# Summing a token's eight expert rows by identity products on TensorE instead of additions on GpSimd

### Which function is being tuned?

```python
# out: one row for each pair (token, expert), already weighted in the kernel
y = (unsorted.reshape(T, 8, 256) * topk_w[..., None]).sum(axis=1)
x = x + y
# then: layernorm(x), in-projection to x_p and z, causal convolution of x_p
# with 4 taps, silu of both; z is stored for later
```

### Which lines change?

The three additions on GpSimd and their two semaphores go. TensorE waits for the load itself and, for each half of the width, multiplies the eight rows of a tile by the identity, one product after another into the same place in `ps_t`, which sums and transposes at once. Loads, ring, and the order of the other work are as before.

```diff
-        sum_step = s.sem("sum_step")
-        summed = s.sem("summed")
...
-                for i in range(TT):
-                    y = got[:, i % GOT]
-                    pool.wait_ge(gathered[i % GOT], 16 * (i // GOT + 1))
-                    pool.tensor_tensor(y[:, 0:4], y[:, 0:4], y[:, 4:8], ALU.add).then_inc(sum_step, 1)
-                    pool.wait_ge(sum_step, 2 * i + 1)
-                    pool.tensor_tensor(y[:, 0:2], y[:, 0:2], y[:, 2:4], ALU.add).then_inc(sum_step, 1)
-                    pool.wait_ge(sum_step, 2 * i + 2)
-                    pool.tensor_tensor(y[:, 0], y[:, 0], y[:, 1], ALU.add).then_inc(summed, 1)
...
                 def turn(c, a):
                     i = c * TPC + a
-                    pe.wait_ge(summed, i + 1)
+                    pe.wait_ge(gathered[i % GOT], 16 * (i // GOT + 1))
                     if i >= 2:
                         pe.wait_ge(added, i - 1)
                     for m in range(KD):
-                        mm = pe.transpose(ps_t[:, i % 2, m, 0:P], got[:, i % GOT, 0, m * P:(m + 1) * P], ident[:])
+                        for j in range(TOPK):
+                            mm = pe.matmul(ps_t[:, i % 2, m, 0:P], got[:, i % GOT, j, m * P:(m + 1) * P], ident[:], start=(j == 0),
+                                           stop=(j == TOPK - 1))
                     mm.then_inc(turned, 1)
```

### What does the profiler show before the change?

How to read it: one execution, slowest core, us unless ns; L and a number is a source line. 1 busy time by engine, 2 the same in 40 slices (tenths; PEclk the granted TensorE clock), 3 DMA queues, 4 the chain that set the end, 5 groups by cost and what they waited for, 6 DMA issues and landing times. The chain is left out here.

```text
span 4556.6 us, 60861 instructions
## 1 busy us (share of the span) xinstructions
PE 3871.7 (85%) x19750; PEld 1915.5 (42%) x19750; DVE 2989.7 (66%) x3739; ACT 2320.1 (51%) x4727; POOL 2262.3 (50%) x2624
## 2 busy tenths in 40 slices
PE   8799999999999999819999999666677777776799
PEld 2333333333333333208988888422223333232333
DVE  5577778788888888523433333354799999999322
ACT  4477777777777777703433333244444444443111
POOL 2444554443323123047777777653777777675000
PEclk8899999999999999959999999888899999998699
DMA  5533222221211221119999999543111111111000
GB/s 191 169 97 83 67 71 78 63 61 58 63 58 45 64 61 46 29 37 331 336 323 324 326 324 291 198 152 120 35 44 42 44 42 38 40 42 37 6 28 23
DMA packets 237729, 511.35 MB, mean 112 GB/s; under 512 B 48649, under 2 KB 114079, under 8 KB 231188
## 3 DMA queue, kind: packets, MB, share of 16 engines
q1 hardware_dynamic: 198372, 431.34, 30.1%
q0 software_dynamic: 39056, 76.24, 5.6%
HBM read 411.20 MB, written 104.60 MB: 113 GB/s over the span
## 5 line engine op out<-in xcount | busy, mean ns | idle before, releaser
L764 DVE TENSOR_REDUCE attn_part_max<-attn_score_q 128x2 f32<-128x1024 f32 (+1 forms) x1152 | 1297.7, 1162 | 305.1 <-PE attn_score_q L1007 202.6
L906 ACT ACTIVATE attn_prob<-attn_score 128x512 f32<-128x512 f32 (+3 forms) x2304 | 1158.2, 565 | 391.9 <-PE attn_score L1045 387.8
L1045 PE MATMUL attn_score<-attn_q_rows,attn_k_rows 99*128 99x512 bf16 (+3 forms) x2304 | 744.8, 364 | 4.1 <-ACT attn_prob L906 4.1
L1923 POOL TENSOR_TENSOR mb_gain<-mb_dtx,mb_b_row 128x2048 f32<-128x2048 f32 x128 | 579.2, 4525 | 274.9 <-DVE mb_h L1969 244.3
L1969 DVE TENSOR_TENSOR_SCAN mb_h<-mb_decay,mb_last,mb_gain 128x512 f32<-128x512 f32 x512 | 617.6, 1265 | 75.1 <-POOL mb_gain L1923 28.3
L1063 PE MATMUL attn_acc<-attn_prob,attn_v_all 128*32 128x512 f32 (+3 forms) x4608 | 624.1, 569 | 5.1 <-DVE attn_part_max L764 4.2
L1853 ACT ACTIVATE mb_decay<-mb_dt,mb_a_col 128x512 f32<-128x512 f32 x512 | 350.0, 686 | 418.4 <-DVE mb_h L1969 415.5
L1781 PE MATMUL mb_ps_y<-mb_ch,mb_ident 128*128 128x512 f32 x1024 | 543.4, 681 | 1.9 <-DVE mb_ch L1977 1.9
L1007 PE MATMUL attn_score_q<-attn_k_rows,attn_q_rows 96*128 96x512 bf16 x1792 | 534.5, 379 | 10.2 <-DVE attn_v_all L755 6.2
L1045 PEld LDWEIGHTS attn_score<-attn_q_rows,attn_k_rows 99*128 99x128 bf16 x2304 | 216.2, 96 | 649.7 <-ACT attn_prob L906 415.5
L1297 PE MATMUL exp_ps_h<-exp_x_k,exp_w_gu 128*128 128x128 f32 x3840 | 483.9, 276 | 3.5 <-DMA exp_w_dn<-in_down 3.4
(11 more groups left out here) (258 smaller groups left out, 4941.9 us busy)
## 6 DMA issues: line engine op xcount, KB each, us to landing
exp_w_gu<-in_gate_up SPq DMA_DIRECT2D x320, 512.0 KB
csin_got<-y_rows SPq DMA_DIRECT2D x32, 1024.0 KB
mb_b_row<-b_rows SPq DMA_DIRECT2D x128, 256.0 KB
exp_w_dn<-in_down SPq DMA_DIRECT2D x320, 64.0 KB
num_rows<-attn_acc_sb SPq DMA_DIRECT2D x128, 128.0 KB
attn_half<-num_rows SPq DMA_DIRECT2D x32, 512.0 KB, 5.5
qk_rows<-qkv_part SPq DMA_DIRECT2D x32, 384.0 KB
attn_q_rows<-qk_rows SPq DMA_DIRECT2D x128, 96.0 KB
```

Of the source, the lines that this page charges most:

```text
L764: dve.tensor_reduce(part_max[:, p % PART_RING, 2 * a:2 * a + 2, q:q + 1], score_q[:, item % 2, :, 0:width], AX_X, ALU.max).then_inc(max_ta ...
L906: act.activation(prob[:, s % 2, r, lo:CH], score[:, item % 3, lo:CH], ACT.Exp, scale=DH ** -0.5).then_inc(score_taken, 1)
L1045: pe.matmul(score[:, item % 3, lo:CH], k_rows[0:ROWS + 3, k0:k0 + P], q_rows[0:ROWS + 3, p % Q_RING, lo:CH], start=True, stop=True).then_i ...
L1923: pool.tensor_tensor(gain[:, g % 2], dtx[:, c % 2], b_row[:, g % RING, :].unsqueeze(1).to_broadcast([P, KI, CH]), ALU.mult).then_inc(gain_ ...
```

### How fast was the old version?

| | |
|---|---|
| time, median of 3 runs | 4558.0 us |
| profiled execution | 4558.36 us, span 4556.6 us |
| TensorE busy over the span | 3871.7 us (85%) |
| VectorE | 2989.7 us (66%) |
| ScalarE | 2320.1 us (51%) |
| GpSimd | 2262.3 us (50%) |
| first load of `csin_got` issued, last tile turned | 2893.7 us, 3125.3 us |

### What was predicted before the run?

TensorE's own work was taken to bound the expert sums stage: a chunk of 35.7 us against 30, about +40 us over seven chunks, plus a few at the start, about +43 us; predicted 4601 us, range 4578 to 4624 us.

### What happened to the run time?

About level: a run takes 0.34% more time than it did.

The change makes the kernel slower: 4576.04 us (median of 7 runs, 4569.08 to 4582.63) against 4560.13 us for the kernel before (7 runs). The ratio is 1.0034, with a 95% interval of 1.0024 to 1.0044. That is +16 us. The forecast was +43 us, 4601 us with 4578 to 4624 us as the range: the direction was right, the size was not, and the time lies just outside the range.

The account below looks back on a forecast made before the run.

Parts of the forecast that it names:

- one of 35.7 us after: Expert sums stage: a chunk after the change, 17.1 us projections and moments, 16.1 us new products, 1.81 and 0.69 us waits.
- The engine that takes the work sets the chunk: Expert sums stage: the sums move to TensorE, the engine with the most work; its chunk grows from 30 to 35.7 us.
- Two passes for each product: Identity products on TensorE: each takes two passes, so a tile's 16 products are 32 passes, about 4.0 us.
- The strongest other way: Identity products take one pass each: chunk about 27.7 us, kernel near 4542 us; any faster outcome was given 0.04.
- The chunk before, "about 30 us": Expert sums stage before the change: 12 GpSimd instructions, four tiles of three, fall into a 30.00 us steady-state window.
- The pass, 0.126 us: Identity products: a 128-column pass with its own weights adds 0.126 us, from 161.5/1284 in the expert stage.
- The waits for ScalarE: Between projections of z in a chunk: TensorE's waits of 1.81 and 0.69 us stay after the change.
- The range, set by the pass alone: Kernel time 4578 to 4624 us, from a pass between 0.107 us and 0.15 us.
- Seven chunks of growth and 3 us at the start: Expert sums stage: seven chunks give about +40 us; first tiles, awaiting loads at a low clock, bring it to about +43.
- "The change removes that wait": Expert sums stage: TensorE's 76.4 us of waiting for GpSimd's sums ahead of the transposes goes away.
- The clock full because TensorE hardly rests: Expert sums stage after the change: TensorE's clock is full, where it was 0.90 in steady state before.

### Why the prediction had the direction right and the size wrong

The main cause of the slower time is that the identity products lie on TensorE's own path, 14.3 us in each chunk of 512 tokens, and replace only 11.5 us: 0.9 us of transposes (two tiles take 0.43 us where they run without a wait) and 10.6 us of waits for GpSimd and of work at a lower clock (31.65 less 17.15, 3.04 and 0.9). Of these 10.6 us the waits are 7.8 us, the mean of six chunks. A chunk went from 31.65 to 34.49 us. With seven of the eight rows left out of the products the kernel took 4506 us instead of 4576, and its chunk 24.07 us.

The forecast of +43 us was added up from a chunk of 30 us before and one of 35.7 us after, seven times, and 3 us for the start. Its mechanism held; terms of this sum were mis-sized.

- **The engine that takes the work sets the chunk: right.** The chunk after the change is the sum of TensorE's own parts to the hundredth: 17.15 us of projections and moments, 14.30 us of products, 3.04 us of waits for ScalarE. Loads issued earlier change nothing there (4574.57 us, chunk 34.49 us).

- **Two passes for each product: right.** 512 products are 1024 instructions. The strongest other way, one pass each as for the transposes, would have made the kernel faster by the forecast's own sum and is out.

- **The chunk before, "about 30 us": wrong, and the largest single error.** It was read by counting 12 GpSimd instructions in a window of 30.00 us. GpSimd works in a burst and then idles for 12.90 us, so a window shorter than the chunk can hold a chunk's instructions whole. One instruction followed from chunk to chunk gives 31.65 us. Over six chunks that is 9.9 us of growth too much.

- **The pass, 0.126 us: too long.** It was busy time divided by the count, in the stage of the experts. Busy time holds the end of the last pass of each block, which the next instruction overlaps. Two lines of the kernel before, from that same stage, give the price by starts:

```profile
2802.36 1.50 PE L1297 MATMUL exp_ps_h<-exp_x_k,exp_w_gu 128*128 128x128 f32 x12
2803.70 0.60 PE L1306 MATMUL exp_ps_y<-exp_w_gu,exp_h_a 128*128 128x256 f32 x2
```

  Twelve passes are listed at 1.50 us, 0.125 us each, but the next instruction starts after 1.34 us, 0.112 us each. The identity products took 0.112 us a pass as well, so a chunk has 14.3 us of them and not 16.1. The waits for ScalarE were a little short (2.50 for 3.04 us). The chunk after came out at 34.49 us and not 35.7, which over six chunks is 7.3 us.

- **The range, set by the pass alone: too narrow.** With 0.112 us a pass and nothing else changed, the forecast's sum gives about 4588 us, well inside its range. The measured 4576 us fell out of it because the chunk of before and the number of chunks had no share in the range. Nor does the lower end follow from the sum: 0.107 us a pass gives about 4584 us and not 4578.

- **Seven chunks of growth and 3 us at the start: too many.** The forecast added 5.7 us for each of seven chunks and 3 us for the first loads. The trace has six full chunks from one variance to the next; what comes ahead of them grew by 2.8 us in all, where 5.7 + 3 us had been counted. That is 5.9 us. The three errors together are 23 us, the whole distance from the 43 us of the forecast to the 19.8 us by which the stage grew. The kernel's time grew by 16 us; outside the stage the profiled execution was about 3 us shorter, and that cause stays open.

- **"The change removes that wait", the one for GpSimd: right, but the wait was only in part GpSimd's.** The trace names GpSimd as the last releaser ahead of the transposes, 76.4 us. GpSimd itself waited 88.2 us for loads, and these left late because each stood behind a store of z in one queue. With the loads merely put ahead of the stores, all GpSimd additions kept, the kernel took 4508.66 us, 49 us less, and the chunk 22.30 us. The sums are the other part: with them gone and the loads still late, in the kernel with one row of eight, it took 4506 us. Late loads and sums together closed a loop, and taking out either opened it. The forecast took the 30 us as given and did not need this to find the direction; but it means that the change paid with TensorE's time for a wait that an order of loads could remove. In the Trainium skill the page "Perfetto Trace Analysis", section "Optimization Strategies", advises to optimise the engines that block TensorE when it idles. This case bears that out only if the blocking is followed one step further back, from GpSimd to its load.

- **The clock full because TensorE hardly rests: right.** After the change the clock is 1.00 in every window of 3 us in the steady part. Before, it fell in each of the six chunks. Windows of the kernel before, just behind a wait for GpSimd (length; busy times; clock; DMA share; GB/s):

```profile
3093.00:3096.00 3.00, 3.00 (x6) 1.41 (x5) 2.60 (x4) 0.00 (x0) 2.92 (x2) 0.50 0.00 0
3096.00:3099.00 3.00, 3.00 (x5) 1.13 (x4) 0.00 (x0) 1.85 (x4) 0.92 (x2) 0.56 0.00 0
3099.00:3102.00 3.00, 3.00 (x9) 1.33 (x8) 2.47 (x4) 1.19 (x2) 0.00 (x0) 1.00 0.00 0
```

  In this chunk TensorE had idled twice for about 4 us, and then worked for some 6 us at half clock, 1.2 GHz, before the full 2.4 GHz came back; in two other chunks it was about 3 us. The Trainium skill's page "TensorE: Matmul & The Clock Gate", section "HAM oscillation — how this bites in real kernels", describes this pattern, a wait followed by work at the lower clock in each round of a loop. The trace agrees, as these windows show. Of the 10.6 us a chunk that the change removed, 2.8 us are left to the lower clock once the waits of 7.8 us are taken off. Keeping TensorE busy through those waits alone left the time at 4555.86 us against 4558.04 (ratio 0.9993, 0.9983 to 1.0003), so what a full clock would have given the kernel before is not settled.

### What carries over to other kernels?

Before work is moved off an engine that others wait for, look at what that engine waits for: here the engine with the name in the wait stood idle itself, 88.2 us, for loads that a shared queue held back. Reordering the queue was worth 49 us here, where moving the work cost 16. Take the length of a loop's round from one instruction's starts, round after round, and not from counts in a window; and take the price of an instruction from a block of the same shape that runs back to back, by starts and not by busy time.

### What was not expected of the hardware?

In each chunk of the kernel before, TensorE waited twice, 3.4 to 4.2 us each, and behind these waits the granted clock was 0.50; two products of 512 columns then took 3.4 us from start to start instead of 1.715 us. The identity products, 16 for each tile with new weights for every pass, ran at 0.112 us a pass, close to a quarter (0.107 us) of the 0.429 us of a pass over 512 columns (1.715/4). Their weight loads are listed at 196 ns each in the mean, longer than the 0.112 us from one pass to the next, and lay beside the products: hardly any time was lost to them.
